# Four graph layers on one core: the attention mask moved from a matmul to a minimum on VectorE in five of eight slots, and four of six norms applied on ScalarE

### Which function is being tuned?

```python
def attention_layer(x, adj):                  # layer 0, 8 heads of 16
    allowed = (adj > 0) | (swapaxes(adj, 1, 2) > 0) | eye
    q, k, v = split(x @ Wqkv.T + bqkv)
    scores = where(allowed, (q * scale) @ k.T, -inf)
    x = _layernorm(x + softmax(scores) @ v @ Wo.T + bo) * ln1_g + ln1_b
    return _layernorm(x + relu(x @ W1.T + b1) @ W2.T + b2) * ln2_g + ln2_b

x = _layernorm(x + attention_layer(x, adj))
x = _layernorm(x + graph_attention(x, adj))   # layer 1: softmax over adj > 0
x = _layernorm(x + relational(x, adj))        # layer 2: 4 relations, masks adj == r
x = _layernorm(x + near_conv(x, adj))         # layer 3: two convolutions with mask adj == 1, elu
```

### What does the change do?

For the slots in `MASKED` the second matmul of a T tile is left out. ScalarE's exponential of the slot is then bounded by VectorE: one `scalar_tensor_tensor` over the slot's four tiles takes the minimum of each exponential and `barred + 2^100`, which is 0 where the mask bars and 2^100 elsewhere (`NEVER` is now -2^100). The V matmuls of such a slot wait for the minimum. For the norms in `SCALAR_NORMS` VectorE negates the mean, GpSimd multiplies it with `rstd`, and ScalarE applies the norm as a scale and a bias in four passes. All tables of order are new, and with them the counts of matmuls that only keep TensorE busy (`FILL`, `BUSY`, `WARM_UP`); two loads of codes and GpSimd's first memsets wait for other things.

```diff
-NEVER = -1e30
+NEVER = -2.0 ** 100
-WARM_UP = (9, 8, 6, 14)
+WARM_UP = (9, 10, 4, 18)
+MASKED = (1, 3, 4, 5, 7)
+SCALAR_NORMS = {'mid': (2, 3), 'late': (0, 1)}
...
@@ TensorE, T
+                    if slot in MASKED:
+                        nc.tensor.matmul(bank_of(g, "T", n)[:, :], k_pack[:, h, kt * P:(kt + 1) * P], q_pack[:, h, :],
+                                         start=True, stop=True).then_inc(shifted, 1)
+                    else:
+                        nc.tensor.matmul(bank_of(g, "T", n)[:, :], k_pack[:, h, kt * P:(kt + 1) * P], q_pack[:, h, :],
+                                         start=True, stop=False)
+                        nc.tensor.matmul(bank_of(g, "T", n)[:, :], ident16[:, :], barred[p][:, kt, :], start=False,
+                                         stop=True).then_inc(shifted, 1)
@@ TensorE, V
-                    pe.wait_ge(exped, g * SCORE_TILES + GROUP * (n + 1))
+                    if n in MASKED:
+                        pe.wait_ge(masked, g * len(MASKED) + (MASKED.index(n) + 1))
+                    else:
+                        pe.wait_ge(exped, g * SCORE_TILES + GROUP * (n + 1))
@@ ScalarE
+                if what == "apply":
+                    src, dst = SOURCE[role], RESULT[role][n]
+                    act.wait_ge(offset_ready[role],
+                                len(SCALAR_NORMS[role]) * g + SCALAR_NORMS[role].index(n) + 1)
+                    for t in range(TILES):
+                        last = nc.scalar.activation(dst[:, t, :], src[:, t, :], ACT.Identity,
+                                                    bias=offset[role][:, t:t + 1], scale=rstd[role][:, t:t + 1])
+                    last.then_inc(normed[role], 1)
@@ VectorE
+                if what == "mask":
+                    kt = n % TILES
+                    dve.wait_ge(exped, g * SCORE_TILES + GROUP * (n + 1))
+                    nc.vector.scalar_tensor_tensor(
+                        probs[n % 4][:, :, :], barred[p][:, kt:kt + 1, :].broadcast_to((P, GROUP, NODES)), -NEVER,
+                        probs[n % 4][:, :, :], ALU.add, ALU.min).then_inc(masked, 1)
...
+                    if k in SCALAR_NORMS[role]:
+                        nc.vector.tensor_scalar(minus_mean[role][:, :].rearrange("p (t o) -> p t o", o=1),
+                                                moments[role][:, :, 0:1], -1.0, None, ALU.mult)
@@ GpSimd, rstd
+                    if n in SCALAR_NORMS[role]:
+                        nc.gpsimd.tensor_tensor(offset[role][:, :], minus_mean[role][:, :], rstd[role][:, :], ALU.mult)
@@ VectorE's steady table, the part with the masks
-    attn.S.31@1 late.pre.1@3 next.barred.0@0 mid.gat_inv.0@2 next.barred.1@0 late.elu.1@3 late.rel_mask.0
-    late.rel_mask.1 late.resid.1@3 late.stats.1@3 late.is_one.0 mid.resid.3@2 mid.stats.3@2 mid.moments.3@2
-    next.barred.2@0 attn.no_edge.0@1 mid.apply.3@2 late.moments.1@3 mid.low.0@2 attn.S.0 attn.S.1 mid.ctx.0
+    attn.S.23@1 attn.S.24@1 late.part.0@3 attn.S.25@1 attn.S.26@1 attn.mask.1@1 attn.S.27@1 late.part.1@3
+    mid.gat_max.0@2 mid.gat_max.1@2 mid.gat_max.2@2 mid.gat_max.3@2 mid.gat_top.0@2 attn.S.28@1 attn.S.29@1
+    attn.S.30@1 attn.S.31@1 late.root.1@3 late.pre.1@3 late.rel_mask.0 late.rel_mask.1 next.barred.2@0 attn.mask.3@1
+    late.elu.1@3 mid.gat_inv.0@2 late.resid.1@3 attn.mask.4@1 attn.mask.5@1 mid.resid.3@2 mid.stats.3@2
+    mid.moments.3@2 late.stats.1@3 attn.mask.7@1 attn.S.0 mid.low.0@2 late.moments.1@3 attn.S.1 attn.S.2 attn.S.3
```

More of the change, by code:

```diff
@@ L125 @@
[L125 to L129, removed]
@@ L200 @@
 ACT_ORDER = order("""
-    next.proj.0@0 mid.z.0@2 mid.ff1.0@2 mid.ff1.1@2 next.proj.1@0 mid.ff1.2@2 mid.ff1.3@2 late.high.0@3 attn.M.0@1
-    next.proj.2@0 late.degree.0@3 attn.T.0@1 attn.T.1@1 late.y3.0@3 late.near.0@3 attn.T.2@1 attn.T.3@1 attn.T.4@1
-    attn.T.5@1 late.elu.0@3 attn.T.6@1 late.part.0@3 late.h1.0@3 attn.T.7@1 attn.T.8@1 attn.T.9@1 mid.y1.0@2
-    attn.T.10@1 late.part.1@3 mid.h.0@2 mid.leaky.0@2 attn.T.11@1 mid.h.1@2 mid.leaky.1@2 mid.leaky.2@2 mid.leaky.3@2
-    mid.gat_top.0@2 late.near.1@3 attn.T.12@1 attn.T.13@1 mid.gat_exp.0@2 mid.gat_exp.1@2 mid.gat_exp.2@2
@@ L206 @@
-    mid.gat_exp.3@2 attn.M.1@1 attn.T.14@1 attn.T.15@1 late.elu.1@3 mid.gat_turn.0@2 mid.gat_turn.1@2 attn.C.0@1
-    mid.gat_turn.2@2 mid.gat_turn.3@2 attn.T.16@1 attn.T.17@1 attn.T.18@1 attn.T.19@1 attn.T.20@1 attn.T.21@1
-    attn.T.22@1 attn.T.23@1 attn.T.24@1 attn.T.25@1 attn.T.26@1 attn.T.27@1 attn.T.28@1 attn.T.29@1 attn.T.30@1
-    attn.T.31@1 mid.high.0@2 mid.C.1 late.agg.0 mid.back.0 late.agg.1 late.agg.2 late.agg.3
+    attn.T.5@1 attn.T.6@1 late.part.0@3 attn.T.7@1 late.h1.0@3 mid.apply.2@2 attn.T.8@1 attn.T.9@1 mid.y1.0@2
@@ new lines @@
+    late.part.1@3 attn.T.10@1 attn.T.11@1 mid.h.0@2 attn.T.12@1 mid.leaky.0@2 mid.h.1@2 mid.leaky.1@2 mid.leaky.2@2
+    mid.gat_top.0@2 mid.leaky.3@2 late.near.1@3 mid.gat_exp.0@2 attn.T.13@1 mid.gat_exp.1@2 attn.M.1@1 mid.gat_exp.2@2
+    mid.gat_exp.3@2 attn.T.14@1 attn.T.15@1 mid.gat_turn.0@2 mid.gat_turn.1@2 attn.T.16@1 attn.T.17@1 late.elu.1@3
+    mid.gat_turn.2@2 mid.gat_turn.3@2 attn.T.18@1 attn.T.19@1 attn.T.20@1 attn.T.21@1 attn.T.22@1 attn.T.23@1
+    attn.T.24@1 attn.T.25@1 attn.T.26@1 attn.T.27@1 attn.T.28@1 attn.C.0@1 attn.T.29@1 attn.T.30@1 attn.T.31@1
@@ L210 @@
+    mid.apply.3@2 mid.high.0@2 mid.C.1 late.agg.0 late.apply.1@3 next.proj.0 mid.back.0 late.agg.1 late.agg.2
+    next.proj.1 late.agg.3 mid.z.0 mid.ff1.0 mid.ff1.1 mid.ff1.2 mid.ff1.3 attn.M.0 late.apply.0 late.high.0
+    late.degree.0 next.proj.2 attn.T.0 attn.T.1 late.y3.0 late.near.0 attn.T.2 attn.T.3 attn.T.4 late.elu.0
 """)
 ACT_RAMP = order("""
-    next.proj.0@1 next.proj.1@1 attn.M.0@0 attn.T.0@0 attn.T.1@0 attn.T.2@0 next.proj.2@1 attn.T.3@0 attn.T.4@0
-    attn.T.5@0 attn.T.6@0 attn.T.7@0 attn.T.8@0 attn.T.9@0 attn.T.10@0 attn.T.11@0 attn.T.12@0 attn.T.13@0 attn.T.14@0
@@ L214 @@
-    attn.M.1@0 attn.T.15@0 attn.C.0@0 attn.T.16@0 attn.T.17@0 attn.T.18@0 attn.T.19@0 attn.T.20@0 attn.T.21@0
+    next.proj.0@1 next.proj.1@1 attn.M.0@0 next.proj.2@1 attn.T.0@0 attn.T.1@0 attn.T.2@0 attn.T.3@0 attn.T.4@0
+    attn.T.5@0 attn.T.6@0 attn.T.7@0 attn.T.8@0 attn.T.9@0 attn.T.10@0 attn.T.11@0 attn.T.12@0 attn.T.13@0 attn.M.1@0
+    attn.T.14@0 attn.T.15@0 attn.T.16@0 attn.T.17@0 attn.T.18@0 attn.T.19@0 attn.T.20@0 attn.C.0@0 attn.T.21@0
     attn.T.22@0 attn.T.23@0 attn.T.24@0 attn.T.25@0 attn.T.26@0 attn.T.27@0 attn.T.28@0 attn.T.29@0 attn.T.30@0
-    attn.T.31@0 mid.C.1@0 mid.back.0@0 next.proj.0@2 mid.z.0@0 next.proj.1@2 mid.ff1.0@0 mid.ff1.1@0 mid.ff1.2@0
@@ L222 @@
-    attn.T.24@1 attn.C.0@1 attn.T.25@1 attn.T.26@1 attn.T.27@1 attn.T.28@1 attn.T.29@1 attn.T.30@1 attn.T.31@1
-    mid.high.0@0 mid.C.1@1 late.agg.0@0 mid.back.0@1 late.agg.1@0 late.agg.2@0 late.agg.3@0
+    attn.T.31@0 mid.C.1@0 next.proj.0@2 mid.back.0@0 mid.z.0@0 mid.ff1.0@0 mid.ff1.1@0 next.proj.1@2 mid.ff1.2@0
+    mid.ff1.3@0 attn.M.0@1 attn.T.0@1 attn.T.1@1 attn.T.2@1 attn.T.3@1 next.proj.2@2 attn.T.4@1 attn.T.5@1 attn.T.6@1
+    attn.T.7@1 mid.apply.2@0 attn.T.8@1 attn.T.9@1 mid.y1.0@0 attn.T.10@1 attn.T.11@1 mid.h.0@0 mid.leaky.0@0
@@ new lines @@
+    attn.T.12@1 mid.leaky.1@0 mid.h.1@0 attn.T.13@1 mid.leaky.2@0 mid.gat_top.0@0 mid.leaky.3@0 mid.gat_exp.0@0
+    mid.gat_exp.1@0 attn.M.1@1 mid.gat_exp.2@0 mid.gat_exp.3@0 attn.T.14@1 attn.T.15@1 mid.gat_turn.0@0 attn.T.16@1
+    attn.T.17@1 mid.gat_turn.1@0 mid.gat_turn.2@0 mid.gat_turn.3@0 attn.T.18@1 attn.T.19@1 attn.T.20@1 attn.T.21@1
+    attn.T.22@1 attn.T.23@1 attn.T.24@1 attn.T.25@1 attn.T.26@1 attn.T.27@1 attn.T.28@1 attn.C.0@1 attn.T.29@1
+    attn.T.30@1 attn.T.31@1 mid.apply.3@0 mid.high.0@0 mid.C.1@1 late.agg.0@0 late.agg.1@0 mid.back.0@1 next.proj.0@3
@@ L224 @@
+    late.agg.2@0 late.agg.3@0 next.proj.1@3 mid.z.0@1 mid.ff1.0@1 mid.ff1.1@1 mid.ff1.2@1 mid.ff1.3@1 late.apply.0@0
+    late.high.0@0 attn.M.0@2 late.degree.0@0 late.y3.0@0 attn.T.0@2 attn.T.1@2 late.near.0@0 next.proj.2@3 attn.T.2@2
+    attn.T.3@2 attn.T.4@2 late.elu.0@0
 """)
 ACT_DRAIN = order("""
-    next.proj.0@15 mid.z.0@13 next.proj.1@15 mid.ff1.0@13 mid.ff1.1@13 mid.ff1.2@13 mid.ff1.3@13 attn.M.0@14
-    late.degree.0@12 next.proj.2@15 late.high.0@12 attn.T.0@14 attn.T.1@14 late.y3.0@12 late.near.0@12 attn.T.2@14
@@ L228 @@
-    attn.T.3@14 attn.T.4@14 late.elu.0@12 attn.T.5@14 attn.T.6@14 late.part.0@12 late.h1.0@12 attn.T.7@14 attn.T.8@14
-    attn.T.9@14 mid.y1.0@13 late.part.1@12 attn.T.10@14 mid.h.0@13 mid.leaky.0@13 mid.leaky.1@13 mid.h.1@13
-    attn.T.11@14 mid.leaky.2@13 mid.leaky.3@13 mid.gat_top.0@13 late.near.1@12 attn.T.12@14 attn.T.13@14
-    mid.gat_exp.0@13 mid.gat_exp.1@13 mid.gat_exp.2@13 mid.gat_exp.3@13 attn.M.1@14 attn.T.14@14 attn.T.15@14
-    mid.gat_turn.0@13 late.elu.1@12 mid.gat_turn.1@13 attn.C.0@14 mid.gat_turn.2@13 mid.gat_turn.3@13 attn.T.16@14
@@ L233 @@
-    attn.T.17@14 attn.T.18@14 attn.T.19@14 attn.T.20@14 attn.T.21@14 attn.T.22@14 attn.T.23@14 attn.T.24@14
```

(85 more changed lines are left out.)

276 lines of the change are left out of this document (128 added, 148 removed), and 8 rows, old and new, of the table FILL.

### What does the profiler show before the change?

How to read it: one execution, slowest core, us unless ns; L and a number is a source line. 1 busy time by engine, 2 the same in 40 slices (tenths; PEclk the granted TensorE clock), 3 DMA queues, 4 the chain that set the end, 5 groups by cost and what they waited for, 6 DMA issues and landing times. The chain is left out here.

```text
span 1233.6 us, 20617 instructions
## 1 busy us (share of the span) xinstructions
PE 1191.6 (97%) x6928; PEld 740.1 (60%) x7011; DVE 924.5 (75%) x3019; ACT 700.3 (57%) x1413; POOL 289.6 (23%) x346
## 2 busy tenths in 40 slices
PE   6989999999999999999999999999999999999885
PEld 2545565666666576666656665665657656665553
DVE  5738486887969687886969789796978788795544
ACT  1335657473755748474665847375574747466432
POOL 2012040313223130313204031321303141221310
PEclk8979999999999999999999999999999999999998
DMA  7551233415051432306041241505133250300000
GB/s 170 133 127 43 69 78 84 89 41 114 18 139 34 103 70 69 87 24 149 18 121 52 70 103 36 120 19 133 39 102 71 70 128 4 84 1 2 9 9 9
DMA packets 30825, 87.59 MB, mean 71 GB/s; under 512 B 5120, under 2 KB 5632, under 8 KB 26624
## 3 DMA queue, kind: packets, MB, share of 16 engines
q1 hardware_dynamic: 25920, 68.97, 20.3%
q0 software_dynamic: 4608, 16.78, 8.1%
q10 hardware_dynamic: 192, 0.52, 0.2%
HBM read 77.60 MB, written 25.17 MB: 83 GB/s over the span
## 5 line engine op out<-in xcount | busy, mean ns | idle before, releaser
L1149 DVE CUSTOM_DVE_ANT_0 ring<-ring,barred 128x512 f32<-128x512 f32 x512 | 346.1, 705 | 34.6 <-PE ring L737 26.8
L981 ACT ACTIVATE probs<-ring 128x512 f32<-128x512 f32 x512 | 280.5, 597 | 126.9 <-PE ring L757 97.0
L755 PE MATMUL ring<-q_pack,k_pack 66*128 66x512 f32 x512 | 246.3, 522 | 4.0 <-DMA q_pack<-shift 3.9
L737 PE MATMUL ring<-k_pack,q_pack 65*128 65x512 f32 x512 | 244.8, 524 | 2.7 <-DMA k_pack<-bounce_k 2.6
L757 PE MATMUL ring<-barred,ident 128*128 128x512 bf16 x435 | 173.6, 399 | 0.0
L1362 POOL TENSOR_TENSOR spread_mid<-moments_mid,eps_tile 128x4 f32<-128x4 f32 x64 | 18.7, 292 | 615.6 <-DVE moments_mid L1167 615.6
L737 PEld LDWEIGHTS ring<-k_pack,q_pack 65*128 65x128 f32 x512 | 96.1, 193 | 57.7 <-issue 27.4
L772 PE MATMUL C_bank<-probs,values 128*32 128x512 f32 x1024 | 122.9, 599 | 0.0
L755 PEld LDWEIGHTS ring<-q_pack,k_pack 66*128 66x128 f32 x512 | 101.1, 197 | 29.4 <-ACT probs L981 11.1
L757 PEld LDWEIGHTS ring<-barred,ident 128*128 128x128 bf16 x512 | 50.5, 99 | 109.5 <-issue 96.7
L1052 ACT ACTIVATE agg_T<-B_bank 128x512 f32<-128x512 f32 x64 | 38.1, 596 | 127.8 <-PE B_bank L867 127.8
(11 more groups left out here) (155 smaller groups left out, 2116.5 us busy)
## 6 DMA issues: line engine op xcount, KB each, us to landing
q_pack<-bounce_q SPq DMA_DIRECT2D x62, 256.0 KB, 4.0
k_pack<-bounce_k SPq DMA_DIRECT2D x62, 256.0 KB, 5.2
codes<-adj POOLq DMA_DIRECT2D x16, 512.0 KB, 5.4
codesT<-adjT POOLq DMA_DIRECT2D x16, 512.0 KB, 5.2
bounce_k<-k_hi SPq DMA_DIRECT2D x16, 512.0 KB, 3.8
x_turned<-xT SPq DMA_DIRECT2D x16, 256.0 KB, 3.1
bounce_q<-q_hi SPq DMA_DIRECT2D x16, 256.0 KB, 2.3
bounce_q<-q_lo SPq DMA_DIRECT2D x16, 256.0 KB, 2.3
```

What stands on the lines that cost most here:

```text
L737: nc.tensor.matmul(bank_of(g, "S", n)[:, :], q_pack[0:ONE_ROW + 1, h, t * P:(t + 1) * P], k_pack[0:ONE_ROW + 1, h, :], start=True, stop=Tr ...
L755: nc.tensor.matmul(bank_of(g, "T", n)[:, :], k_pack[:, h, kt * P:(kt + 1) * P], q_pack[:, h, :], start=True, stop=False)
L981: nc.scalar.activation(probs[slot % 4][:, j, :], bank_of(g, "T", n)[:, :], ACT.Exp, scale=SCALE).then_inc(exped, 1)
L1149: nc.vector.tensor_tensor_reduce(out=bank, in0=bank, in1=barred[p][:, n % TILES, :], scale=1.0, scalar=-3e38, op0=ALU.add, op1=ALU.max, ac ...
```

### What were the times without the change?

| what | before |
|---|---|
| time, median of 3 (lowest to highest) | 1235.72 us (1233.14 to 1238.31) |
| profiled execution: time, span | 1235.42 us, 1233.6 us |
| mean granted TensorE clock | 0.984 |
| TensorE busy | 1191.6 us (97%) |
| VectorE busy | 924.5 us (75%) |
| ScalarE busy | 700.3 us (57%) |
| GpSimd busy | 289.6 us (23%) |

### Faster or slower?

The edit cost 0.9% of the run time.

The changed kernel took 1248.61 us (median of 6 runs, 1243.94 to 1250.04) against 1237.43 us of the kernel before, measured beside it: a ratio of 1.009, 95% interval 1.0067 to 1.0113. It is slower, by about 11 us (0.9%), clear of the noise.

The account below looks back on a forecast made before the run. The prediction took TensorE to bound the steady part: 69 us shed, some 60 us of it where TensorE bounds, a quarter to a third given back to waits, about 44 us left. Forecast 1190 us, range 1172 to 1216 us.

Parts of the forecast that it names:

- the prediction's list of waits: TensorE's new waits: V matmuls one 2.2 us mask pass later, S tiles holding one of three ring banks longer.
- The prediction's rival: VectorE's masks stop the ring; TensorE idles 5.5 us per graph against 4.3 us shed; near 1255 us; slower given 0.06.
- VectorE's load: Five masks add 11 us per graph, sixteen norm applications leave (5.5 us): net +6 us, from about 55 to 61 us.
- 79% for the kernel before: VectorE's share in the windows of 200 to 1233 us, taken as about 55 of 69 us per graph.
- The gain on TensorE: 20 T-tile matmuls fewer per graph at 0.215 us: 4.3 us per graph, 69 us in all, some 60 us where TensorE bounds.
- a quarter to a third of 60 us: Share of TensorE's gain given back to waits for masks and ring banks, leaving about 44 us.
- The front and the tail: Prologue and drain, taken as even: no gain or loss from the change there.

### Why was the prediction wrong?

The prediction was 1190 us, faster; the kernel took 1248.61 us, slower than 1237.43 us.

**Main cause of the outcome: a collision between GpSimd and VectorE, once in each graph.** ScalarE's norm needs an offset that GpSimd computes, 4 values per partition, in 0.20 us. In the changed kernel it starts 0.07 us after VectorE's mask of slot 7, takes 2.28 us and ends with the mask; ScalarE's norm, the split into halves and at last TensorE wait behind it, TensorE for 1.6 us per graph, and in 5 of the 11 graphs from 200 to 1000 us its clock was at 1.2 GHz for the eight matmuls behind the wait (2.96 us and not 1.52 us). With VectorE's last late aggregation (and the negation behind it) moved ahead of that mask, which adds and removes no work, the offset took 0.20 us, TensorE's wait was gone and the kernel took 1225.25 us, 23 us less. That alone turns a gain of about 12 us into a loss of 11 us. The step that failed is the prediction's list of waits: it counted the negations as small work on VectorE, had no term at all for GpSimd's product, and looked for waits only behind the masks and in the ring of banks. It didn't follow the norm's chain, which got longer by two hops, to the matmuls that wait for it. That the wait ends when the collision ends shows twice: with the piece moved, and with all five masks cut to 16 columns and nothing moved (1207.23 us, one run), where TensorE no longer waited for the norm either.

**The prediction's rival came near the time by luck.** It had the masks stop the ring of banks, with TensorE idle 1.1 us beside each of the five, and the kernel at 1255 us. The time is 6 us from that, the mechanism is not: in 700 us TensorE waited 1.5 us in all for the S tiles' maxima and 0.2 us for masks, and 16.3 us for the norm, once in each graph.

**VectorE's load was sized a little low and was the wrong worry.** The step was +6 us per graph, to 61 us in a period of 65, "94%, so VectorE has almost no slack to hide its order in". Its 79% for the kernel before is a misreading: 79.41 us was the mean of windows of 103.3 us, which is 77%, the drain included. A mask took 2.29 us against 2.2 us, the load grew by 7.4 us per graph, and in the changed kernel VectorE was busy 630.5 us of 700, which is 64.3 us per graph: at a period of 65 us it would have been full. But with four of the five masks cut to 16 columns VectorE lost 79 us of work in 700 us and the kernel still took 1246.34 us. VectorE's length of work did not set the time; one of its instructions, by where it stood, did.

**The gain on TensorE was mis-sized.** The step was "512-column matmuls of two-byte data start 0.215 us apart, and that is what one costs": 4.3 us per graph, 60 us in all. The spacing is right for the aggregation matmuls that it was read from, which follow each other freely. The kernel before with the 20 matmuls left out and nothing in their place took 1214.76 us; in the profiled executions a graph took 1.65 us less, 25 us over 15 graphs, and by the medians the kernel took 18 us less. In the new tables the difference between masks in matmuls and masks nearly free was 2.6 us per graph, 39 us. The runs show a part of the reason: where T tiles follow each other without a break, ScalarE frees a bank each 0.51 us, and a tile took 0.49 us with two matmuls and 0.50 us with one. Over a whole graph the T tiles gave back 2.3 us of the 4.3 us. TensorE's 99.9% busy hid that: the ends of matmuls are modelled, and with 20 of them left out TensorE still read 690.87 us busy of 700.

The Trainium skill, page "Perfetto Trace Analysis", section "Identifying the Most-Contended Engine", says that the busy share of matmuls is not a good measure of how close a kernel is to the limit, because they are pipelined; this case's trace agrees that it is no good measure, by that 690.87 us of 700.

**What was given back otherwise.** The prediction took a quarter to a third of 60 us off for waits behind the masks. Measured: 1.1 us per graph, 17 us (69.72 us per graph with the collision moved away against 68.61 us with all masks cut to 16 columns). The size was right, the place only in part: of the five masks the four early ones cost 0.24 us per graph, and TensorE's wait for masks, 6.5 us in 700 with the collision moved away, is nearly all for the last one, that of slot 7. In the changed kernel itself hardly any of it shows (0.2 us in 700). What the sum lacked are 1.17 us per graph, 18 us, by which the new tables and ScalarE's norms are slower than the kernel before when the masks are back in the matmuls (71.21 against 70.04 us); which of the two it is stays open. The graph adds up as 70.04 + 1.17 - 2.60 + 1.11 + 1.62 = 71.34 us: tables and norms, matmuls gone, masks, collision. The terms depend on the order in which they are taken (the matmuls are 1.65 us in the old tables, 2.60 us in the new), and each comes from single profiled executions.

**The front and the tail were taken as even.** The front is 9.9 us shorter, the tail 4.1 us longer (no run shows why), so 6 us in favour of the change. With that the forecast's error of 57 us (46 us less was forecast, 11 us more came) adds up: 24 us collision, 21 us too much for the matmuls, 18 us for tables and norms, less these 6 us. In the front the reason reads in the windows of 25 to 50 us, before and after, and in TensorE's timeline of the kernel before:

```profile
25.00:50.00 25.00, 22.33 (x91) 12.07 (x92) 15.82 (x44) 5.23 (x10) 1.05 (x2) 0.78 0.74 200
```

```profile
25.00:50.00 25.00, 24.79 (x121) 12.83 (x121) 22.94 (x59) 9.07 (x16) 1.06 (x2) 1.00 0.77 208
```

```profile
27.24 2.07 PE L719 MATMUL C_bank<-x_turned,wts 128*128 128x512 f32 x2 [3.79 <-DMA x_turned<-xT]
28.32 1.84 PE L737 MATMUL ring<-k_pack,q_pack 65*128 65x512 f32 x2
```

Before, TensorE stood idle for 3.79 us until 27.24 us, and its granted clock from 25 to 50 us was 0.78, a mix of 1.2 and 2.4 GHz. The changed kernel has the next graph's projection later in its order and runs S tiles and filling matmuls there, and its clock stays at 1.00. No run isolates this; the windows and the timeline are all that carries it.

### What carries over to other kernels?

When work moves to another engine, follow each chain that got a hop to the instruction that waits at its end, and look at what runs beside every short GpSimd operation in it: here a 2.3 us VectorE operation made a 0.2 us one take 2.3 us. Price a matmul that is to go by leaving it out, or in the stretch where it stands by the pace at which its bank comes free, not by its spacing in another chain. An engine at 92% whose work can be cut by an eighth without any change in time is no bound; one run with its instructions narrowed tells.

### What did the runs show of the hardware?

- A GpSimd `tensor_tensor` that starts while VectorE runs a `scalar_tensor_tensor` on two SBUF operands gets through only when that one is done: 2.28 us for 0.20 us of work, ending 0.06 us after the mask, and 3.02 us for the 1.01 us of `rstd_late` when that was the one beside the mask, ending 0.86 us after it. The mask itself did not get longer (2274 to 2294 ns over all 80 of the changed kernel). With the masks cut to 16 columns the longest product took 244 ns. The Trainium skill, page "SBUF — State Buffer", section "SBUF: two separate sides", says the same as a rule: a VectorE operation with two SBUF inputs and a GpSimd operation that reads SBUF share a pair of ports, which the one that starts first holds for its whole instruction while the other waits. The trace agrees where VectorE starts first; no run here was read for the other order.
- A tile with one 66x512 matmul can take as long as one with a second 128x512 matmul behind it: 0.50 us against 0.49 us, at ScalarE's 0.51 us per exponential with a ring of three banks.
- Behind the same 1.64 us of idle time TensorE's granted clock fell in some graphs and not in others: in the changed kernel in 5 of 11 (at 353 us the matmuls behind it start 0.40 to 0.43 us apart, at 425 us 0.22 us). With the idle time gone it fell in none of the graphs from 200 to 1000 us.
